# A new layout of the PSUM banks in three attentions, residual blocks by fp32r products, and four smaller moves in a Flamingo-like block

## The chip, the cores and the metric

One Trainium2 chip, all 8 cores. Each core computes one batch element of the whole block; nothing is exchanged. Engines of a core: TensorE (PE), VectorE (DVE), ScalarE (ACT), GpSimd (POOL) and SyncE (SP), which only issues DMAs. The metric is the device time of the slowest core in microseconds.

## The reference, cut to what matters

```python
x = x + tanh(g_xattn[0]) * L0_xattn(layernorm(x), ctx, ctx, mask, Wq, bq, ...)   # 16 heads of 16
x = x + tanh(g_ffn[0])   * L0_ffn(layernorm(x), ...)
x = x + tanh(g_xattn[1]) * L1_xattn(layernorm(x), ctx, ctx, Wq, bq, ...)
x = x + tanh(g_ffn[1])   * L1_ffn(layernorm(x), Wg, bg, W1, W2)
# L0_ffn: h = x + attention(rmsnorm(x));  h + moe(rmsnorm(h)): 8 swiglu experts 256-512-256, top 2
# L1_ffn: 8 LoRA experts of rank 64 with gelu, top 2, softmax of the two gates
# attention: softmax(q k^T / 4) v, then @ Wo.T + bo
```

Shapes per core: x and ctx 512 x 256, fp32. Products are made from fp32r high and low parts: three products (high x high, low x high, high x low) where full accuracy is needed.

## The kernel before

Five stages in sequence: attention 0 (cross, masked), attention 1 (self, inside the first FFN), the experts ("swiglu"), attention 2 (cross), the LoRA block. Every engine has its own written-out program; semaphores tie them.

**An attention** projects K and Q, then walks over 46 steps (`STEPS`). Heads go in pairs (`PAIRS` = 8), the two heads of a pair (`SIDES`) in the two halves of the array's rows; a pair takes four steps, one per tile of 128 keys or queries (`NT`).

- Step i < 32: TensorE scores two units (queries x keys) into two PSUM banks `M_BANK` (`score_alone`, L817, three-part products of the first two pairs; `score`, L833, from stacked rows). VectorE takes the maximum of each bank (L1365), and `maxed` counts. `M_BACK` says how many units back the bank was last used; TensorE waits for that one's maximum (`wait_for_bank`). The first 12 units go over four banks (0 to 3), the others over three (0 to 2).
- At steps 5, 9, ... 33 (`N_AT`) TensorE transposes a pair's maxima ("N", L708), which GpSimd has split in parts (`split_max`), ScalarE (the last VectorE) copies them, and a DMA puts them into the stacked operand of the queries.
- Eight steps later (`LAG`) TensorE scores the unit again, transposed and with the maximum subtracted (`score_again`, L862), into `E_BANK` (3, 4, 6 in turn; from unit 52 on four banks). ScalarE makes the exps (L1150).
- Two steps later again (`PV_AT`) TensorE multiplies probs by values (`weigh`, L911). Two pairs fill one bank, then ScalarE copies it (`copy_out`, L1104, at `O_COPY_AT`). The banks alternate: `PV_BANKS` = (5, 7, 5, 7). N and the projections of V (L694) and bias (B, L702) use banks 7 and 5 as well, so N, V and B wait for each other's copies.
- Closing, steps 35 to 45: "O" transposes the weighed sums (L714), VectorE normalizes, "OT" transposes back (L718), ScalarE or VectorE copies to `o_t`, "Y" is the output product (L725) in banks 0 and 1. Before Y these banks get the residual (`add_residual`, L881, one fp32 product with the unit matrix for each of two blocks, steps 37 and 40) and the first half of the output product (`add_first_chunk`, L890).
- `keep_clock` (L868) writes products of the unit matrix with itself that nobody reads. `WARM_CLOSING` = 2 of them stand before the last O, the last OT and the first Y. Each shows as two instructions.

**LoRA block:** logits ("L", L735), their transposition by a product ("LT", L741), gating by a chain on VectorE, transposed gates ("GT", L746), four blocks of first-layer products (`experts_in`, L978, six products each), spread of the gates over ranks (L1005), gelu, second layer (L987, L1016).

**Start:** SP issues the DMAs of constants, x, context, mask and weights in that order.

Of the kernel before, what the change touches and what calls it, by code (L numbers as in the profile page):

```python
# [11 lines left out]
F32 = mybir.dt.float32  # L12
# [63 lines left out]
O_COPY_AT = [PV_AT[2 * g + 1][-1] + 1 for g in range(NG)]  # L76
# [15 lines left out]
M_BACK = [min((b for b in range(1, u + 1) if M_BANK[u - b] == M_BANK[u]), default=None) for u in range(UNITS)]  # L92

# [114 lines left out]
def build(nc, ins, out_d):  # L208
# [30 lines left out]
    def const(name, rows=slice(0, P)):  # L239
# [50 lines left out]
    exp_early = sb("exp_early", [P, 1])  # L290

# [40 lines left out]
        "const_loaded ctx_loaded x_loaded mask_loaded lora_loaded")  # L332
    bias_loaded = sems("first_bias_loaded second_bias_loaded")
# [101 lines left out]
    def _(sp):  # L435
# [84 lines left out]
    def _(pool):  # L520
# [48 lines left out]

        def split_max(layer, i):  # L570
# [26 lines left out]
        for i in range(PAIRS):  # L597
# [5 lines left out]
            if i in (2, 3, 4):  # L603
                split_weight(2, i - 2)

# [27 lines left out]
        for i in range(PAIRS):  # L633
# [3 lines left out]
            if i in (2, 3):  # L637
                split_lora(i - 2)
        for q in range(NQ // 2):
# [8 lines left out]
    def _(pe):  # L648
        def task(stage, kind, i, piece=None):
# [53 lines left out]
            elif kind == "N":  # L703
                pe.wait_ge(max_split, PAIRS * stage + i + 1)
                done = [g for g in range(NG) if PV_BANKS[g] == x_bank[k] and PV_AT[2 * g + 1][-1] < N_AT[i]]
                if done:
                    pe.wait_ge(pv_taken, NG * stage + done[-1] + 1)
# [41 lines left out]
        def attention(layer):  # L749
# [7 lines left out]
            for i in range(STEPS):  # L757
# [8 lines left out]
                if i in WARM_STEPS[layer]:  # L766
                    keep_clock(WARM_STEPS[layer][i])
# [6 lines left out]
                for kind, k, _ in during[layer].get(i, ()):  # L774
                    if (kind, k) in (("O", NG - 1), ("OT", NC - 1)) or (kind, k) == ("Y", 0):
# [9 lines left out]

        def wait_for_bank(layer, i):
            backs = [u + 1 - M_BACK[u] for u in (SIDES * i, SIDES * i + 1) if M_BACK[u]]
            if backs:
                pe.wait_ge(maxed, UNITS * layer + max(backs))
# [46 lines left out]
        def score_again(layer, i):  # L836

            pair, kt = i // NT, i % NT
            if i < len(WARM_NO_WEIGHING[layer]):
                keep_clock(WARM_NO_WEIGHING[layer][i])  # L840
            if kt == 0:
                pe.wait_ge(max_loaded[pair], 16 * SIDES * (layer + 1))
            if i == 0:
                pe.wait_ge(maxed, UNITS * layer + FOUR_UNTIL)
# [7 lines left out]
            if any(E_BACK[SIDES * i + side] is None and E_BANK[SIDES * i + side] in M_BANK[FOUR_UNTIL:] for side in range(SIDES)):  # L852
# [11 lines left out]

        def keep_clock(matmuls, bank=PV_BANK):

# [6 lines left out]
        def add_residual(layer, pair):  # L873

            if pair == 0:
                pe.wait_ge(maxed, UNITS * (layer + 1))
                if CROSS[layer]:
                    pe.wait_ge(res_biased, layer // 2 + 1)
                else:
                    pe.wait_ge(kept, NT)  # L880
            pe.matmul(ps[:, x_bank[x_index[layer, "Y", pair]], :], ident, (x_res if CROSS[layer] else h_res)[:, 2 * pair:2 * pair + 2, :],  # L881
                      start=True, stop=False)
# [8 lines left out]

        def weigh(layer, pair, kt):
# [4 lines left out]
            if kt == 0:  # L897
                if pair == 0:
                    pe.wait_ge(v_set, 2)
                if pair % 2 == 0:  # L900
                    after(pe, pv_taken, NG * layer + pair // 2 - 1)
                    behind = max(i for i in range(PAIRS) if N_AT[i] < PV_AT[pair][0])
                    if behind in N_BY_DVE:
# [655 lines left out]
```

## Time and profile before

| | |
|---|---|
| three runs | 421.26 us median (419.75 to 447.78) |
| profiled execution | 421.28 us, span of its slowest core 419.4 us |
| cores | 416.0 to 419.4 us, granted clock 0.999 to 1.000 |
| busy share of the span | PE 96%, DVE 69%, ACT 49%, POOL 30% |
| chain that ended last | PE 89%, DVE 5%, DMA 2%, ACT 2%, issue 2% |
| page's clock row | 9 in all 40 slices |

PE is the time in matmuls, PEld the weight loads that overlap them; as loads are issued ahead, the start of a PEld row shows best when TensorE came to a group. A row of the timeline merges like instructions in sequence. Its bracket gives the engine's idle time ahead of it and what ended it. Stages by time: attention 0 to 92 us, attention 1 to 175, experts to 317, attention 2 to 394, LoRA to the end.

### The profile page before, as it was taken

What the parts mean: (1) busy time and instruction counts of PE and PEld (TensorE: products, weight loads), DVE (VectorE), ACT (ScalarE), POOL (GpSimd) and SP (SyncE); (2) the same over time, 40 slices, a digit from 0 to 9 for tenths busy, and PEclk for the clock granted to TensorE, in tenths of its full rate; (3) what the DMA queues carried; (4) which work ended last, traced back from release to release, by engine and by line L of the source; (5) the groups of instructions that cost most, each with busy time, mean ns of one, the idle gap of its engine ahead of it and who ended that gap; (6) DMA issues with size and microseconds to landing.
All of it is one profiled execution on the core that took longest, in us unless ns stands there. A gap on an engine that the chain in (4) does not pass through costs nothing.

```text
span 419.4 us, 7287 instructions; the slowest of 8 cores (416.0 to 419.4 us)
## 1 busy us (share of the span) xinstructions
PE 402.2 (96%) x2734; PEld 273.1 (65%) x2734; DVE 287.5 (69%) x548; ACT 204.5 (49%) x383; POOL 125.5 (30%) x146
## 2 busy tenths in 40 slices
PE   3999999999999999999999999999999999999997
PEld 3756333487544335878888888888898553334966
DVE  3686998236979952568867777777766889962546
ACT  1623888724168886546242333332211348885142
POOL 2400532004133102454554563645220116000002
PEclk9999999999999999999999999999999999999999
DMA  7295300401741000920043141200223500000001
GB/s 179 64 189 156 128 3 2 152 8 58 182 111 32 3 2 11 341 101 3 0 152 107 45 150 32 120 2 0 102 67 90 152 2 5 3 4 0 2 2 50
DMA packets 10918, 29.47 MB, mean 70 GB/s; under 512 B 1764, under 2 KB 2660, under 8 KB 9860
## 3 DMA queue, kind: packets, MB, share of 16 engines
q1 hardware_dynamic: 9496, 25.31, 20.1%
q10 hardware_dynamic: 1388, 3.70, 2.9%
q8 instruction: 22, 0.36, 0.4%
q14 instruction: 12, 0.10, 0.1%
HBM read 18.52 MB, written 0.52 MB: 45 GB/s over the span
## 4 chain that ended last, share of the span: by engine, by line
PE 89%; DVE 5%; DMA 2%; ACT 2%; issue 2%; SPq 0%; DVEq 0%; ACTq 0%
PE ps L931 21%; PE ps L911 13%; PE ps L948 11%; PE ps L862 8%; PE ps L833 8%; PE ps L868 5%; PE ps L817 4%; PE ps L682 4%; PE ps L694 2%; DMA h_res<-in_ctx 2%; DVE neg_max L1365 2%; PE ps L666 2%; PE ps L714 2%; PE ps L881 2%; PE ps L725 1%
## 5 line engine op out<-in xcount | busy, mean ns | idle before, releaser
L1365 DVE TENSOR_REDUCE neg_max<-ps 128x1 f32<-128x512 f32 x192 | 122.9, 685 | 20.1 <-PE ps L833 11.3
L1150 ACT ACTIVATE probs<-ps 128x512 f32<-128x512 f32 x192 | 104.1, 599 | 29.7 <-PE ps L862 29.3
L911 PE MATMUL ps<-probs,v_aug 128*32 128x256 f32 x768 | 61.3, 391 | 0.0
L1184 ACT ACTIVATE o_t<-ps 128x512 f32<-128x512 f32 x32 | 19.1, 598 | 81.3 <-PE ps L931 81.3
L931 PE MATMUL ps<-x_part,stacks 128*128 128x512 f32 x192 | 46.6, 392 | 0.0
L931 PE MATMUL ps<-x_part,odd_space 128*128 128x512 f32 x192 | 46.5, 391 | 0.0
L862 PE MATMUL ps<-stacks 50*128 50x512 f32 (+1 forms) x192 | 44.5, 457 | 1.3 <-ACT probs L1150 1.3
L576 POOL CAST max_parts<-neg_max 128x8 fp32r<-128x8 f32 x24 | 4.6, 190 | 125.1 <-DVE neg_max L1365 125.1
L868 PE MATMUL ps<-consts 128*128 128x128 f32 x242 | 36.5, 292 | 3.6 <-DMA consts<-in_consts 3.6
L931 PEld LDWEIGHTS ps<-x_part,stacks 128*128 128x128 f32 x192 | 35.1, 188 | 7.2 <-ACT x_part L1049 0.2
L931 PEld LDWEIGHTS ps<-x_part,odd_space 128*128 128x128 f32 x192 | 35.1, 188 | 6.7
L868 PEld LDWEIGHTS ps<-consts 128*128 128x128 f32 x242 | 32.8, 203 | 7.8 <-DMA consts<-in_consts 3.6
L833 PE MATMUL ps<-stacks 48*128 48x512 f32 (+1 forms) x144 | 35.8, 492 | 1.4 <-DVE neg_max L1365 1.1
L833 PEld LDWEIGHTS ps<-stacks 48*128 48x128 f32 (+1 forms) x144 | 13.6, 183 | 30.4 <-DVE neg_max L1365 26.5
L911 PEld LDWEIGHTS ps<-probs,v_aug 128*32 128x32 f32 x768 | 15.1, 108 | 25.7 <-ACT probs L1150 14.3
L862 PEld LDWEIGHTS ps<-stacks 50*128 50x128 f32 (+1 forms) x192 | 18.4, 183 | 16.0 <-ACT probs L1150 6.1
L948 PEld LDWEIGHTS ps<-stacks,qk_part 128*128 128x128 f32 x192 | 25.0, 191 | 1.6 <-POOL qk_part L621 0.4
L948 PE MATMUL ps<-stacks,qk_part 128*128 128x256 f32 x192 | 25.6, 283 | 0.0
L948 PE MATMUL ps<-odd_space,odd_hid 128*128 128x256 f32 x128 | 25.1, 282 | 0.0
L817 PE MATMUL ps<-qk_part,odd_space 64*128 64x512 f32 x144 | 22.9, 425 | 1.3 <-DVE neg_max L1365 0.8
L948 PEld LDWEIGHTS ps<-odd_space,odd_hid 128*128 128x128 f32 x128 | 20.8, 191 | 0.5
L1434 DVE TENSOR_TENSOR o_raw<-o_t,ps 128x512 f32<-128x512 f32 x16 | 11.0, 688 | 14.0 <-PE ps L931 14.0
(172 smaller groups left out, 581.6 us busy)
## 6 DMA issues: line engine op xcount, KB each, us to landing
stacks<-qk_part SPq DMA_DIRECT2D x68, 128.0 KB, 3.0
probs<-in_exp_w SPq DMA_DIRECT2D x5, 1536.0 KB, 7.0
raw<-in_exp_w SPq DMA_DIRECT2D x2, 1536.0 KB, 8.1
w_raw<-in_att_w ACTq DMA_DIRECT2D x6, 256.0 KB, 2.8
raw<-in_exp_w ACTq DMA_DIRECT2D x1, 1536.0 KB, 6.6
raw<-in_lora_w SPq DMA_DIRECT2D x2, 512.0 KB, 4.1
w_raw<-in_att_w SPq DMA_DIRECT2D x3, 256.0 KB, 8.2
wo<-in_att_w SPq DMA_DIRECT2D x3, 256.0 KB, 3.3
```

The costliest lines, as they stand in the source:

```text
L682: last = pe.matmul(out, w_part[wp][:, m, c, tile(i)], data[ap][:, c, :], start=(n, c) == (0, 0), stop=(n, c) == (K_PIECES - 1, NC - 1))
L817: last = pe.matmul(banks[side], q_alone[at, pair, qp, t * P:t * P + P], qk_part[at, 1, kp, 0, :], start=n == 0 and not MASKED_LAYER[layer] ...
L833: pe.matmul(ps[:, M_BANK[SIDES * i + side], :], q_stack[at, pair, t * P:t * P + P], k_stack[at, pair, :], start=True, stop=True).then_inc( ...
L862: pe.matmul(ps[:, E_BANK[SIDES * i + side], :], k_stack[at, pair, kt * P:kt * P + P], q_stack[at, pair, :], start=True, stop=True).then_in ...
L868: pe.matmul(ps[:, bank, 0:P], ident, ident, start=True, stop=True)
L911: last = pe.matmul(ps[at:at + VW, PV_BANKS[pair // 2], cols], v_aug[:, kt, SIDES * pair + side, :], probs[:, (NT * pair + kt) % PROBS, sid ...
L931: last = pe.matmul(dst[:, f % 2, :], part(e, wp, which)[:, c * FF + f * P:c * FF + f * P + P], x_part[ap][:, c, :], start=k == 0, stop=k == 5)
L948: last = pe.matmul(ps_y[:, t % 2, 0:D], hid_part[e % 2][ap][:, f, t * P:t * P + P], part(e, wp, 2)[:, f * D:f * D + D], start=k == 0, stop ...
L1150: act.activation(probs[:, slot, side, :], ps[:, E_BANK[SIDES * e + side], :], ACT.Exp, scale=SCALE).then_inc(exped, 1)
L1184: act.activation(silu[:, f % 2, :], ps_g[:, f % 2, :], ACT.Silu).then_inc(silu_made, 1)
L1365: dve.tensor_reduce(neg_max[:, pair % 2, side, t:t + 1], ps[:, M_BANK[SIDES * i + side], :], AX.X, ALU.max, negate=True).then_inc(maxed, 1)
L1434: dve.tensor_tensor(hid[f % 2][:, :], silu[:, f % 2, :], ps_u[:, f % 2, :], ALU.mult)
```

## The change

- Scores and N share a ring of four banks (0, 1, 2, 5), each user taking the next bank in order of issue: two units a step, N in between. Everyone waits for the user four places back (`wait_for_ring`), a score bank for its maximum, an N bank for ScalarE's copy. So N, like the units, holds a place.
- Probs by values go to bank 7 alone. The first weighing of a group waits for the copy of the group before, the very first for the last V or B. `copy_out` of the first three groups moves one step earlier in ScalarE's program, behind the first of the two exps of that step instead of ahead of both.
- Each residual block is two fp32r products (high and low part, `res_part`, with an fp32r unit matrix) instead of one fp32 product. GpSimd makes the parts (`split_residual`) after pair 6 of attention 0 and pair 5 of the others; `gate_wo(0)` moves behind pair 7.
- The unit products before the last O and the last OT go; those before Y stay. The unit products of the early steps write to other banks.
- LoRA: two products of the first expert block move behind LT, two of the last one ahead of GT.
- The DMA of x is issued ahead of that of the constants.

```diff
 N_AT = [NT * i + 5 for i in range(PAIRS)]
-O_COPY_AT = [PV_AT[2 * g + 1][-1] + 1 for g in range(NG)]
+O_COPY_AT = [PV_AT[2 * g + 1][-1] + (g == NG - 1) for g in range(NG)]
...
-PV_BANK = 5
-PV_BANKS = (5, 7, 5, 7)
-N_BANK = [7, 7, 7, 7, 5, 5, 7, 7]
+SPARE_BANK = 3
+PV_BANK = 7
 O_BANK = 5
 X_BANK = 7
-FOUR_UNTIL = 12
-M_BANK = [(0, 1, 2, 3)[u % 4] if u < FOUR_UNTIL else (0, 1, 2)[u % 3] for u in range(UNITS)]
...
+M_RING = (0, 1, 2, 5)
+RING_ORDER = []
+for _i in range(max(N_AT) + 1):
+    if _i < SCORE_STEPS:
+        RING_ORDER += [("M", SIDES * _i + _side) for _side in range(SIDES)]
+    if _i in N_AT:
+        RING_ORDER.append(("N", N_AT.index(_i)))
+RING_BANK = {user: M_RING[k % len(M_RING)] for k, user in enumerate(RING_ORDER)}
+RING_BACK = {user: RING_ORDER[k - len(M_RING)] if k >= len(M_RING) else None for k, user in enumerate(RING_ORDER)}
...
+        sp.dma_start(x_res[:, :, :], tiles_of(ins["x"])).then_inc(x_loaded, 16)
         sp.dma_start(consts[:, 0:CONST_FIRST], ins["consts"][:, 0:CONST_FIRST]).then_inc(const_loaded, 16)
-        sp.dma_start(x_res[:, :, :], tiles_of(ins["x"])).then_inc(x_loaded, 16)
...
+        def split_residual(layer):
+            source = x_res if CROSS[layer] else h_res
+            pool.tensor_copy(ident_fast, ident).then_inc(res_high, 1)
+            pool.tensor_copy(res_part[0], source[:, :, :]).then_inc(res_high, 1)
+            pool.wait_ge(res_high, 2 * layer + 2)
+            pool.tensor_tensor(res_part[1], source[:, :, :], res_part[0].bitcast(F32), ALU.subtract).then_inc(res_split, 1)
...
             if i == 6:
+                pool.wait_ge(res_biased, 1)
+                split_residual(0)
+            if i == 7:
                 gate_wo(0)
...
             elif kind == "O":
-                pe.wait_ge(pv_taken, NG * stage + max(i, NG - 2) + 1)
+                pe.wait_ge(pv_taken, NG * stage + i + 1)
...
-                    if (kind, k) in (("O", NG - 1), ("OT", NC - 1)) or (kind, k) == ("Y", 0):
+                    if (kind, k) == ("Y", 0):
                         keep_clock(WARM_CLOSING, WARM_CLOSING_BANK)
...
+        def wait_for_ring(layer, users):
+            before_them = [RING_BACK[user] for user in users if RING_BACK[user]]
+            units = [u + 1 for kind, u in before_them if kind == "M"]
+            if units:
+                pe.wait_ge(maxed, UNITS * layer + max(units))
+            for kind, n in before_them:
+                if kind == "N":
+                    pe.wait_ge(x_act, x_act_of((layer, "N", n)))
...
-            pe.matmul(ps[:, x_bank[x_index[layer, "Y", pair]], :], ident, (x_res if CROSS[layer] else h_res)[:, 2 * pair:2 * pair + 2, :],
-                      start=True, stop=False)
+            for part in range(2):
+                pe.matmul(ps[:, x_bank[x_index[layer, "Y", pair]], :], ident_fast, res_part[part][:, 2 * pair:2 * pair + 2, :],
+                          start=part == 0, stop=False)
...
                 if pair % 2 == 0:
-                    after(pe, pv_taken, NG * layer + pair // 2 - 1)
+                    after(pe, pv_taken, NG * layer + pair // 2)
...
-            experts_in(0)
+            experts_in(0, (0, 1))
             task("lora", "LT", 0)
+            experts_in(0, (2,))
             experts_in(1)
             experts_in(2)
+            experts_in(3, (0,))
             task("lora", "GT", 0)
-            experts_in(3)
+            experts_in(3, (1, 2))
...
-                if i in O_COPY_AT[:NG - 1]:
-                    copy_out(layer, O_COPY_AT.index(i))
...
                         act.activation(probs[:, slot, side, :], ps[:, E_BANK[SIDES * e + side], :], ACT.Exp,
                                        scale=SCALE).then_inc(exped, 1)
+                        if side == 0 and i in O_COPY_AT[:NG - 1]:
+                            copy_out(layer, O_COPY_AT.index(i))
```

## Rows read from the trace of the kernel before

**Rows 1.** Timeline, middle of attention 0: start, us, engine, operation, count [idle before <-releaser].

```profile
50.36 0.18 PEld L833 LDWEIGHTS ps<-stacks 50*128 50x128 f32 x2 [0.51 <-DVE neg_max L1365]
...
56.05 0.18 PEld L833 LDWEIGHTS ps<-stacks 50*128 50x128 f32 x2 [0.42 <-DVE neg_max L1365]
...
56.48 0.09 PEld L708 LDWEIGHTS ps<-consts,max_parts 128*16 128x16 f32 x1 [0.25 <-issue]
...
56.69 0.18 PEld L862 LDWEIGHTS ps<-stacks 52*128 52x128 f32 x2
...
57.12 0.16 PEld L911 LDWEIGHTS ps<-probs,v_aug 128*32 128x32 f32 x8 [0.25 <-issue]
...
57.29 1.09 ACT L1150 ACTIVATE probs<-ps 128x512 f32<-128x512 f32 x2 [0.22 <-PE ps L862]
57.69 0.19 PEld L833 LDWEIGHTS ps<-stacks 50*128 50x128 f32 x2 [0.41 <-DVE neg_max L1365]
...
57.94 0.19 PEld L862 LDWEIGHTS ps<-stacks 52*128 52x128 f32 x2
...
58.23 1.97 DVE L1365 TENSOR_REDUCE neg_max<-ps 128x1 f32<-128x512 f32 x3 [0.36 <-PE ps L833]
...
61.61 0.19 PEld L833 LDWEIGHTS ps<-stacks 50*128 50x128 f32 x2 [0.48 <-DVE neg_max L1365]
```

**Rows 2.** Timeline of step 37 of attention 0, residual product and the product behind it.

```profile
79.23 0.30 PEld L881 LDWEIGHTS ps<-x_res,consts 128*128 128x128 f32 x2 [0.41 <-issue]
...
80.29 0.19 PEld L862 LDWEIGHTS ps<-stacks 52*128 52x128 f32 x2 [0.76 <-ACT probs L1150]
```

**Rows 3.** Chain of work that ended last, in order of time: start, us, what.

```profile
86.79 0.45 PE ps L868 x4
...
88.54 0.44 PE ps L868 x4
...
89.99 1.97 PE ps L725 x8
91.95 3.12 PE ps L868 x28
...
195.31 2.75 PE ps L931 x12
```

**Rows 4.** Timeline, GpSimd, end of attention 0 and middle of attention 2.

```profile
66.88 1.56 POOL L552 TENSOR_SCALAR wo<-wo,gates 128x512 f32<-128x512 f32 x1
72.13 0.19 POOL L576 CAST max_parts<-neg_max 128x8 fp32r<-128x8 f32 x1 [3.69 <-DVE neg_max L1365]
...
346.03 1.04 POOL L629 CAST w_part<-raw 128x1024 fp32r<-128x1024 f32 x1
347.15 2.37 POOL L631 TENSOR_TENSOR w_part<-raw,w_part 128x1024 fp32r<-128x1024 f32 x1
```

**Rows 5.** Timeline of the closing of attention 0, last weighing and its copy.

```profile
85.09 0.16 PEld L911 LDWEIGHTS ps<-probs,v_aug 128*32 128x32 f32 x8 [0.76 <-issue]
...
85.80 0.60 ACT L1104 ACTIVATE w_raw<-ps 128x512 f32<-128x512 f32 x1 [2.24 <-PE ps L911]
```

**Rows 6.** Timeline of the openings of attention 0, 1 and 2.

```profile
31.28 0.97 PE L694 MATMUL ps<-w_part,c_part 128*128 128x256 f32 x6 [0.36 <-ACT gates_t L1063]
...
115.73 0.50 PE L833 MATMUL ps<-stacks 48*128 48x512 f32 x2 [0.87 <-DVE neg_max L1365]
...
338.64 0.50 PE L833 MATMUL ps<-stacks 48*128 48x512 f32 x2 [0.22 <-DVE neg_max L1365]
```

**Rows 7.** Timeline of the LoRA block, the transposing product of the logits.

```profile
402.28 0.96 PEld L741 LDWEIGHTS ps<-consts,x_norm 16*128 16x128 f32 x8 [0.35 <-issue]
```

**Rows 8.** Timeline of the start.

```profile
3.61 3.35 PE L868 MATMUL ps<-consts 128*128 128x128 f32 x14 [3.61 <-DMA consts<-in_consts]
6.92 1.40 DVE L1223 BATCH_NORM_STATS2 stats<-x_res 128x6 f32<-128x256 f32 x4 [6.92 <-DMA x_res<-in_x]
...
10.06 1.94 PE L661 MATMUL ps<-consts,h_res 128*128 128x128 f32 x8 [3.10 <-DMA h_res<-in_ctx]
```

More of the change, by code:

```diff
@@ L290, in build @@
     exp_early = sb("exp_early", [P, 1])
+    res_part = [odd_space[:, 1, i * NT * D:(i + 1) * NT * D].rearrange("p (t d) -> p t d", t=NT) for i in range(2)]
+    ident_fast = odd_space[:, 1, 2 * NT * D:2 * NT * D + P]
     flat = lambda t: t.rearrange("p a b -> p (a b)")
@@ L766, in attention @@
                 if i in WARM_STEPS[layer]:
-                    keep_clock(WARM_STEPS[layer][i])
+                    keep_clock(WARM_STEPS[layer][i], SPARE_BANK)
                 if 0 <= i - LAG < SCORE_STEPS:
@@ L784, in attention @@
                         add_first_chunk(layer, t)
+        def wait_for_ring(layer, users):
[6 more added lines that the diff above has]
+                    pe.wait_ge(x_act, x_act_of((layer, "N", n)))
         def wait_for_bank(layer, i):
-            backs = [u + 1 - M_BACK[u] for u in (SIDES * i, SIDES * i + 1) if M_BACK[u]]
-            if backs:
-                pe.wait_ge(maxed, UNITS * layer + max(backs))
+            wait_for_ring(layer, [("M", SIDES * i + side) for side in range(SIDES)])
         def score_alone(layer, i):
@@ L851, in score_again @@
             last_unit = SIDES * i + SIDES - 1
-            if any(E_BACK[SIDES * i + side] is None and E_BANK[SIDES * i + side] in M_BANK[FOUR_UNTIL:] for side in range(SIDES)):
+            if any(E_BACK[SIDES * i + side] is None and E_BANK[SIDES * i + side] in M_RING for side in range(SIDES)):
                 pe.wait_ge(maxed, UNITS * (layer + 1))
@@ L890, in add_first_chunk, with x_bank_free @@
             pe.matmul(out_tile(layer, t), o_t[:, 0, t * P:t * P + P], wo[:, layer, 0, :], start=False, stop=False)
+        def x_bank_free(layer):
+            early_tasks = [task for task in order if task[0] == layer and task[1] in ("V", "B") and task[3] == X_BANK]
+            return (x_act, x_act_of(early_tasks[-1][:3])) if early_tasks else (x_act, x_act_of((layer, "K", 1)))
         def weigh(layer, pair, kt):
@@ L899, in weigh @@
                     pe.wait_ge(v_set, 2)
+                    pe.wait_ge(*x_bank_free(layer))
                 if pair % 2 == 0:
-                    after(pe, pv_taken, NG * layer + pair // 2 - 1)
-                    behind = max(i for i in range(PAIRS) if N_AT[i] < PV_AT[pair][0])
-                    if behind in N_BY_DVE:
-                        pe.wait_ge(x_dve, x_dve_of((layer, "N", behind)))
-                    else:
-                        pe.wait_ge(x_act, x_act_of((layer, "N", behind)))
+                    after(pe, pv_taken, NG * layer + pair // 2)
             cols = slice(pair % 2 * QH, pair % 2 * QH + QH)
@@ L910, in weigh @@
                     at = VW * (SIDES * half + side)
-                    last = pe.matmul(ps[at:at + VW, PV_BANKS[pair // 2], cols], v_aug[:, kt, SIDES * pair + side, :],
+                    last = pe.matmul(ps[at:at + VW, PV_BANK, cols], v_aug[:, kt, SIDES * pair + side, :],
                                      probs[:, (NT * pair + kt) % PROBS, side, QH * half:QH * half + QH],
@@ L972, in lora, with experts_in @@
             LOW_ORDER = (0, 2, 1, 3)
-            def experts_in(q):
-                k = 0
-                for c in range(NC):
-                    for wp, ap in PASSES:
+            def experts_in(q, products=(0, 1, 2)):
+                for n in products:
+                    wp, ap = PASSES[n]
+                    for c in range(NC):
                         last = pe.matmul(ps_h[:, q, :], l1_part[wp][:, c, q * P:q * P + P], x_part[ap][:, c, :],
-                                         start=k == 0, stop=k == 5)
-                        k += 1
-                last.then_inc(h_made, 1)
+                                         start=(n, c) == (0, 0), stop=(n, c) == (2, NC - 1))
+                if products[-1] == 2:
+                    last.then_inc(h_made, 1)
             def experts_out(q):
```

28 lines of the change are left out of this document (16 added, 12 removed).

## The prediction

> **What bounds the kernel now.** I read the cores first (416.0 to 419.4 us, no die apart), then the page's busy shares and its chain of work that ended last, then the chain in order of time, and last the timeline inside each stage. PE is busy 96% of the span and carries 89% of the chain; VectorE is busy 69% and carries 5%. The average hides that the attention loops are shared by three engines. In a step of the middle of a loop TensorE issues two score products for the maxima (call them M), two score products for exp (E) and eight probs-by-values products (W); every fourth step also transposes maxima (N). Their starts show the spacing: N to E 0.21 us, E to W 0.43, W to M 0.57, M to E 0.25, M to N 0.43 [rows 1]. So TensorE alone needs 0.25 + 0.43 + 0.57 = 1.25 us for a step and 0.43 + 0.21 + 0.43 + 0.57 = 1.64 with N, and 3 x 1.25 + 1.64 = 5.39 for a pair of heads (four steps). The pair from 56.05 to 61.61 took 5.56, the pair from 50.36 to 56.05, with a copy of a finished weighing bank by ScalarE in it, 5.69 [rows 1]. VectorE reduces one score bank in 1.97 / 3 = 0.66 us, a step in 1.3, and sat 0.36 idle after the N step [rows 1]: today M may not start until the first bank of the step just before is reduced, so TensorE can get no lead from which the long N step could be covered. ScalarE is as near: from E to its exp 0.60, from the exp to the next E 0.65 [rows 1], a cycle of 1.25 that the three E banks set and the change leaves alone. The three engines need 1.25, 1.25 and 1.3 us, so freeing one of them can't give much.
>
> Outside the loops TensorE is the bound nearly everywhere: closings, projections and experts run without gaps, so a product taken out there is time gained.
>
> All sums are against the profiled execution, 421.28 us, whose span is 419.4 with 1.9 around it. The median of the three runs is 421.26, the same, so nothing is rescaled.
>
> **Residual products.** Three attentions add two residual blocks each, as fp32 products with 512 columns. One takes from 79.23 to 80.29, 1.06 us [rows 2]. In its place stand two fp32r products with 512 columns; twelve such products take 2.75 us, 0.229 each [rows 3], so 0.46. Gain 0.60 x 6 = 3.6 us. In those steps ScalarE waits for TensorE, so all of it reaches the path. Bounds: 3.0 (0.56 for the two, if their weight loads show) to 3.6.
>
> GpSimd has to split the residual for it: a copy of ident, a cast of 128x1024 and a subtraction of 128x1024. Rows of the same size took 1.04 and 2.37 us, with ident some 3.7 [rows 4]. What hides it is the gap in which it waits for VectorE's maxima: in layer 0 from 66.88 (the wo scaling, moved behind) to 72.13, 5.2 us [rows 4]. If it came late, the split of the last maxima would be, and then N, the loads of the maxima and E behind it. It costs nothing while a pair takes over some 4.5 us. The residual is wanted only at step 37.
>
> The Trainium skill ("GPSIMD Engine Reference", on its SBUF interfaces) says that GpSimd shares them with VectorE, and that it is two-input VectorE work that suffers. VectorE's reductions here have one input, out of PSUM, so the sum stands without it.
>
> **Closing.** After the last weighing TensorE goes first chunk, unit products, O, first chunk, unit products, OT, unit products, output. The first two groups of unit products go. They show 0.45 us each on the chain [rows 3]. Does something else wait in their place? O needs ScalarE's copy: weighing at 85.09, copy 85.80 to 86.40 [rows 5], and the two chunks end at 86.79 [rows 3], so O can follow at once. OT needs VectorE's normalization of that O, which moves with it and by the spacing comes within 0.1 us of TensorE. Gain 0.9 a layer, 2.7 in all; bounds 1.5 to 2.7.
>
> **Openings.** N no longer shares bank 7 with V and B, and M waits for older reductions. Of the gaps seen today I count those that this frees: 0.36 before V in layer 0, 0.87 before M of step 8 in layer 1, 0.22 before the same in layer 2 [rows 6]. But N takes a place in the ring of four. In the step after N, M must wait for the first unit of the step before, in the first such step one unit more than today (0.66 [rows 1]), which in layer 1 takes back about half of the 0.87. For VectorE- or ScalarE-bound waits that go as well (N behind V in layer 1, M of step 7 in layer 2) I add 0.5. Sum 0.36 + 0.4 + 0.22 + 0.5 = 1.5; bounds 0.5 to 2.2.
>
> **Loops.** Without the M wait a pair could come down from 5.56 to 5.39, 0.17; five and a half pairs a layer, 0.9. Since the ScalarE cycle is equally tight I take 0.5 a layer, bounds 0 to 0.9. Against it stands the price of one weighing bank. The first W of the next two pairs now waits for the copy, and the copy sits between the two exps of a step. From W to the copy 0.71, the copy 0.60 [rows 5], 0.1 to be seen: the next W at 1.41 behind the last, where TensorE would be there at 0.57 + 0.25 + 0.43 = 1.25. The second exp and all behind it slip by about 0.5, ScalarE's idle share of a step is 0.1 to 0.2, so E of the step after next is late by 0.35 in all. Today a copy costs 5.69 - 5.56 = 0.13. That is 0.22 more for two copies a layer, and the third, in a step without M where today nothing waits, costs about 0.4: 0.84. Net loss 0.84 - 0.5 = 0.35 a layer, 1.0 in all; bounds: gain 2.7 (waits gone, copies at no more than today's price) to loss 4.5 (nothing from the ring, a copy at 0.8).
>
> **LoRA.** Two of six products of the first expert block go behind LT, 2 x 0.229 = 0.46 [rows 3]. LT was queued behind them at 402.28 [rows 7], with its logits read by ScalarE before. The gating chain starts 0.46 sooner. GT moves before only a third of the last block, so that the spread product has four products of that block ahead of it instead of six, while VectorE copies GT. Gain 0.5; bounds 0.2 to 0.6.
>
> **x first.** x and constants swap places in SP's queue; the context behind them lands as before. Unit products start when the constants land, today at 3.61, and take 3.35 [rows 8]. With x ahead the constants land about where x does today, 6.92, and the unit products end at 10.3, where the first context transposes start today at 10.06 [rows 8]: 0.2 lost. But there is no idle time between them any more. The 14 unit products ran at 3.35 / 14 = 0.239 us, while 28 later ones take 3.12, 0.111 each [rows 3], and the eight transposes at 10.06 take 0.24 each [rows 8]: by spacing that is the lower of the two levels, 1.2 and 2.4 GHz, though the granted clock of those stretches reads 1.00. If the higher level comes sooner, some of transposes and first projections shrink; weights and ScalarE copies then bound. I take a gain of 0.3; bounds 0.3 lost to 1.0 gained.
>
> The Trainium skill ("TensorE: Matmul & The Clock Gate", What's actually happening) has it that "the default state is throttled, and activity releases the throttle". The slow spacing after the idle stretch agrees with it. By that rule the new order gains at the start, and thinner closings are a risk.
>
> **Sum.** -3.6 - 2.7 - 1.5 + 1.0 - 0.5 - 0.3 = -7.6: 421.3 - 7.6 = 413.7 us, 1.8% faster. Two per cent, about what a measurement of this kernel can tell from no change, ends at 412.8.
>
> **Rivals.**
> Free loop (0.22): the copies hide behind the first exp and TensorE runs at its own pace. For it: VectorE's idle 0.36 and TensorE's waits on maxima [rows 1]. Against it: ScalarE's cycle. It turns the 1.0 loss into a gain of up to 2.7: 410.0 to 412.5.
> Costly handover (0.17): copy and N queue behind exps, the copy costs 0.8 to 0.9, the ring brings nothing. For it: ScalarE's narrow slack. 9 x 0.5 = 4.5 more: 417 to 419.
> Handover above all gains (0.03), the rival on the other side: one weighing bank, nine handovers. Slower than before from 0.37 + 7.6 / 9 = 1.2 us each; at a whole N step, 1.64, it would be 9 x 1.27 = 11.4 more: 425. Against it: W to copy to W adds up to 1.41 against 1.25 [rows 5].
> Clock (0.04): with the unit products out, VectorE and ScalarE waits are idle time, and TensorE falls to the lower level before the output. Output 1.97 [rows 3], the last OT and the next first transposes, some 4.2 us a layer, would double: 12.6 more, 426. It decides from 7.6 us of full-rate work. Against it: the gaps left are under 0.3 us, and the granted clock is 1.00 throughout.
> That the change doesn't do what it says: N in the ring leaves the wait as it is after each N step, so the four banks are four in half the steps only. That is in my 0.5.
>
> **How the numbers follow.** My forecast has 0.54, own range 412.0 to 415.6, about a fifth of it under 412.8: 0.11. Faster by over 2%: 0.22 + 0.11 = 0.33. Slower by over 2% (429.7) needs the clock at its worst: 0.02. Within: 0.65. Low 411.0 leaves out the best third of the free loop (0.08), high 417.8 the worse half of the costly handover and the last two (0.09 + 0.07).
>
> **What would show it.** Residual: L881's successor in pairs 0.46 apart, GpSimd done before its last maxima. Closing: last weighing to output 0.9 shorter. Loops: pairs without copy 5.4 to 5.5, VectorE idle longer but TensorE's waits on maxima gone except after N; W waiting for ScalarE's copy, about 0.17, three times a layer, and E after it. LoRA: last expert block to output unchanged, LT 0.46 earlier. Start: unit products up to the first transposes. The prediction is wrong if pairs with a copy exceed 5.9, if the residual steps stay ScalarE-bound, or if the spacing of products doubles in a closing.

## The result and the profile after

The changed kernel takes 415.03 us (median of 10 runs, 414.07 to 415.49); the kernel before, beside it, 421.06. The ratio is 0.9873, 95% interval 0.986 to 0.9887: 1.3% faster, which is within 2%. Ratios, intervals and counts of cores, here and below, leave out executions in which one die lay over 1% behind the other or which were over 1.5% above the fastest of their kernel. The prediction was 413.7 with a range of 411.0 to 417.8.

The page of the profiled execution (414.67 us), beside 419.4 us of span before:

```profile
span 412.7 us, 7279 instructions; the slowest of 8 cores (411.2 to 412.7 us)
...
PE 394.8 (96%) x2710; PEld 269.1 (65%) x2710; DVE 286.9 (70%) x548; ACT 204.8 (50%) x383; POOL 137.0 (33%) x155
...
PE 88%; DVE 5%; ACT 3%; issue 2%; DMA 1%; ACTq 0%; POOL 0%; SPq 0%; DVEq 0%; POOLq 0%
...
L1400 DVE TENSOR_REDUCE neg_max<-ps 128x1 f32<-128x512 f32 x192 | 121.9, 685 | 18.8 <-PE ps L866 9.6
...
L944 PE MATMUL ps<-probs,v_aug 128*32 128x256 f32 x768 | 61.3, 391 | 2.1 <-ACT w_raw L1139 1.1
...
L866 PE MATMUL ps<-stacks 48*128 48x512 f32 (+1 forms) x144 | 35.7, 492 | 0.0
```

The shares are those of before. What changed is small and in the last two rows. TensorE has no idle time ahead of M, the scores for the maxima (L866), any more (1.4 us before, most of it behind VectorE's maxima). W, probs by values (L944), now has idle time behind ScalarE's copy, three times 0.38 us of it in the third copies. With 7.6 us forecast and 6 got, the work is to find each piece. I followed the starts of the same products through both traces (core 7 before, core 6 after). The table has, for each stretch between two such products, by how much it grew (+) or shrank (-); three figures are the three attentions:

| stretch | forecast, us | between the two traces, us |
|---|---|---|
| start, up to the first score product | -0.3 | -1.58 |
| openings, up to the first W (three) | -1.5 | -0.13, -0.72, -0.29 |
| loops with two copies | -0.2 | -0.46, -0.27, -0.31 |
| third copy | +1.2 | +0.44, +0.44, +0.45 |
| residual, six pairs | -3.6 | -0.79, -0.78, -0.79 |
| closing, last W to output | -2.7 | -0.67, -0.66, -0.66 |
| output of layer 1 to the experts | 0 | +0.66 |
| LoRA | -0.5 | -0.55 |
| sum, up to the spread products | -7.6 | -6.7 |

Each profile shows its slowest core, and the kernel before spreads its cores at the start: their first score products begin at 16.46 to 19.84 us, mean 17.89, after the change at 16.04 to 18.26, mean 17.27. On a mean core the start therefore gave 0.6, not 1.6, and the sum is 5.7; the mean of the eight spans fell by as much, from 417.6 to 411.9. The other rows hardly depend on the core: for the three openings the means of the eight cores are -0.16, -0.64 and -0.30.

**Loops.** TensorE, then ScalarE, in the middle of attention 0, a pair of heads with a copy and one without:

```profile
49.89 0.50 PE L866 MATMUL ps<-stacks 50*128 50x512 f32 x2
...
55.64 0.50 PE L866 MATMUL ps<-stacks 50*128 50x512 f32 x2
...
61.09 0.49 PE L866 MATMUL ps<-stacks 50*128 50x512 f32 x2
```

```profile
50.02 0.60 ACT L1139 ACTIVATE o_raw<-ps 128x512 f32<-128x512 f32 x1
50.52 1.57 ACT L1183 ACTIVATE probs<-ps 128x512 f32<-128x512 f32 x3
```

The pair without a copy takes 61.09 - 55.64 = 5.45 us (5.56 before [rows 1]), the one with it 5.75 (5.69). A copy costs 0.3 instead of 0.13. Both answer to the steps of the prediction, 5.4 to 5.5 for a pair without a copy and 0.35 for a copy.

**The third copy.** Timeline behind the last M of attention 0, TensorE and ScalarE:

```profile
71.32 0.64 PE L944 MATMUL ps<-probs,v_aug 128*32 128x256 f32 x8
...
72.77 0.64 PE L944 MATMUL ps<-probs,v_aug 128*32 128x256 f32 x8 [0.38 <-ACT w_raw L1139]
...
73.77 0.64 PE L944 MATMUL ps<-probs,v_aug 128*32 128x256 f32 x8
```

```profile
72.03 0.60 ACT L1139 ACTIVATE w_raw<-ps 128x512 f32<-128x512 f32 x1
```

From W to W it is 1.45, of which 0.38 are spent waiting for the copy; the next such step, without a copy, takes 1.00.

**Residual and closing.** TensorE in step 37 of attention 0, then the closing:

```profile
76.93 0.64 PE L944 MATMUL ps<-probs,v_aug 128*32 128x256 f32 x8
77.50 0.73 PE L913 MATMUL ps<-odd_space 128*128 128x512 f32 x2
78.17 0.50 PE L896 MATMUL ps<-stacks 52*128 52x512 f32 x2
```

```profile
82.58 0.64 PE L944 MATMUL ps<-probs,v_aug 128*32 128x256 f32 x8
...
84.55 1.03 PE L922 MATMUL ps<-wo,o_t 128*128 128x256 f32 x4
84.75 0.26 DVE L1331 RECIPROCAL rec<-ps 128x16 f32<-128x16 f32 x1 [2.58 <-PE ps L739]
85.04 0.42 DVE L1333 TENSOR_TENSOR x_norm<-ps,rec 128x256 f32<-128x256 f32 x1
85.58 0.42 PEld L743 LDWEIGHTS ps<-consts,x_norm 128*128 128x128 f32 x4 [0.41 <-issue]
...
86.80 1.97 PE L750 MATMUL ps<-wo,o_t 128*128 128x256 f32 x8
```

The two fp32r products hold TensorE from 77.50 to 78.17, 0.67 us, where the fp32 one took 1.06 [rows 2]: a gain of 0.39, not 0.60. From the last weighing to the output product it is 86.80 - 82.58 = 4.22, where it was 89.99 - 85.09 = 4.90 [rows 3, rows 5]. In the closing the four chunk products need 0.86 us to the next product (seen below, where the unit products are put back), so OT (L743) could start at 84.55 + 0.86 = 85.41; it starts at 85.6, behind VectorE's normalization, which ends at 85.46. So part of the time of the unit products taken out had covered a wait for VectorE.

**Ahead of the experts.** VectorE, GpSimd and TensorE at the norm:

```profile
167.45 0.84 DVE L1267 TENSOR_TENSOR small<-mean_var 128x4 f32<-128x4 f32 x1
```

```profile
162.04 6.23 POOL L634 TENSOR_TENSOR stacks<-raw,stacks 128x512 fp32r<-128x512 f32 x5 [1.02 <-ACT stacks L1124]
```

```profile
170.60 1.46 PE L693 MATMUL ps<-consts,x_norm 128*128 128x128 f32 x8 [1.40 <-DVE x_norm L1280]
```

A VectorE operation on 4 columns takes 0.84 us and ends at 168.29, just behind the last of GpSimd's five multiplications at 168.27. On all eight cores it takes 0.82 to 0.84. In the kernel before it takes 0.18 or 0.19 on all eight. There the two rows are:

```profile
172.62 0.18 DVE L1232 TENSOR_TENSOR small<-mean_var 128x4 f32<-128x4 f32 x1
```

```profile
166.55 6.24 POOL L610 TENSOR_TENSOR stacks<-raw,stacks 128x512 fp32r<-128x512 f32 x5 [1.42 <-ACT stacks L1089]
```

The multiplications ended at 172.79, with the operation, so there was nothing to wait out. The change moved the norm 5.2 us earlier and the multiplications only 4.5.

**Start and openings.** TensorE at the start:

```profile
6.22 3.35 PE L902 MATMUL ps<-consts 128*128 128x128 f32 x14 [6.22 <-DMA consts<-in_consts]
9.37 1.91 PE L688 MATMUL ps<-consts,h_res 128*128 128x128 f32 x8
...
11.93 1.17 PE L693 MATMUL ps<-consts,x_norm 128*128 128x128 f32 x8
```

The kernel before had, for the same eight products as the last row:

```profile
12.64 1.92 PE L666 MATMUL ps<-consts,x_norm 128*128 128x128 f32 x8
```

The openings after the change, TensorE and then ScalarE:

```profile
32.03 0.98 PE L721 MATMUL ps<-w_part,c_part 128*128 128x256 f32 x6 [0.67 <-ACT v_aug L1093]
...
109.40 0.97 PE L850 MATMUL ps<-qk_part,odd_space 64*128 64x512 f32 x6 [0.39 <-DVE neg_max L1400]
...
112.01 0.40 PE L866 MATMUL ps<-stacks 48*128 48x512 f32 x2
```

```profile
29.67 1.88 ACTq L389 DMA_DIRECT2D stacks<-gates_t  x2
31.60 0.38 ACT L1093 ACTIVATE v_aug<-ps 128x256 f32<-128x256 f32 x1 [1.95 <-issue]
```

The idle 3.10 us ahead of the context transposes are gone [rows 8], and the eight products behind them take 1.17 instead of 1.92: TensorE comes to full spacing sooner. The idle 0.36 and 0.87 are gone too [rows 6]. In attention 1 a new wait of 0.39 stands ahead of a score group behind N, the half that the prediction had N's place in the ring take back. And in attention 0 the V product behind the freed one now waits 0.67 for ScalarE's copy of V, which stands in ScalarE's queue behind the issue of two loads, 1.88 us long.

### The profile page after: what moved, and what is told of

Same layout as the page of the kernel before. It is cut to its first block, busy times and chain, and to the rows that moved or that the text cites. A ratio compares the mean times of both kernels' runs of the same rounds, so it can differ in the third digit from the quotient of the medians.

```text
span 412.7 us, 7279 instructions; the slowest of 8 cores (411.2 to 412.7 us)
## 1 busy us (share of the span) xinstructions
PE 394.8 (96%) x2710; PEld 269.1 (65%) x2710; DVE 286.9 (70%) x548; ACT 204.8 (50%) x383; POOL 137.0 (33%) x155
## 4 chain that ended last, share of the span: by engine, by line
PE 88%; DVE 5%; ACT 3%; issue 2%; DMA 1%; ACTq 0%; POOL 0%; SPq 0%; DVEq 0%; POOLq 0%
PE ps L964 21%; PE ps L944 12%; PE ps L981 11%; PE ps L896 8%; PE ps L866 7%; PE ps L902 5%; PE ps L709 4%; PE ps L850 3%; DVE neg_max L1400 2%; PE ps L739 2%; PE ps L750 1%; PE ps L922 1%; PE ps L1011 1%; PE ps L721 1%; PE ps L693 1%
## 5 line engine op out<-in xcount | busy, mean ns | idle before, releaser
L944 PE MATMUL ps<-probs,v_aug 128*32 128x256 f32 x768 | 61.3, 391 | 2.1 <-ACT w_raw L1139 1.1
L902 PE MATMUL ps<-consts 128*128 128x128 f32 x218 | 32.6, 293 | 6.2 <-DMA consts<-in_consts 6.2
L866 PE MATMUL ps<-stacks 48*128 48x512 f32 (+1 forms) x144 | 35.7, 492 | 0.0
L902 PEld LDWEIGHTS ps<-consts 128*128 128x128 f32 x218 | 28.9, 203 | 10.1 <-DMA consts<-in_consts 6.2
L944 PEld LDWEIGHTS ps<-probs,v_aug 128*32 128x32 f32 x768 | 15.4, 107 | 26.5 <-ACT probs L1183 14.0
L866 PEld LDWEIGHTS ps<-stacks 48*128 48x128 f32 (+1 forms) x144 | 13.4, 183 | 26.9 <-DVE neg_max L1400 23.9
```

Of the source, the lines that this page charges most:

```text
L866: pe.matmul(ps[:, M_BANK[SIDES * i + side], :], q_stack[at, pair, t * P:t * P + P], k_stack[at, pair, :], start=True, stop=True).then_inc( ...
L902: pe.matmul(ps[:, bank, 0:P], ident, ident, start=True, stop=True)
L944: last = pe.matmul(ps[at:at + VW, PV_BANK, cols], v_aug[:, kt, SIDES * pair + side, :], probs[:, (NT * pair + kt) % PROBS, side, QH * half ...
```

## The experiments

Most executions of the changed kernel lie within 0.7 us of its median, and it (415.03) wasn't timed beside its edits, which ran on three chips; so small differences rest on the traces. The chips are alike: the cores of the kernel before whose clock didn't fall average 417.4, 417.0 and 417.0 us on the three. Where nothing else is said, a kernel below is an edit of the changed one.

**Constants first.** The two loads of x and the constants change places in SP's queue.

```diff
-        sp.dma_start(x_res[:, :, :], ...).then_inc(x_loaded, 16)
         sp.dma_start(consts[:, 0:CONST_FIRST], ...).then_inc(const_loaded, 16)
+        sp.dma_start(x_res[:, :, :], ...).then_inc(x_loaded, 16)
```

> The changed kernel with the constants loaded before x again, nothing else. Theory one (the gain at the start is that of the slowest core alone): over the eight cores the first score product came 0.6 us earlier on average in the changed kernel and 1.6 us earlier on the slowest one (19.84 to 18.26), so the time rises by 0.6 to 1.6 us, to 415.6 to 416.6, and the first C product starts after an idle time again. Theory two (the prediction's term): 0.3 us, so 415.3.

415.97 us, +0.94; the first score products come at 18.14 on average (17.27 with x first) and at 19.72 at the latest (18.26). That is in theory one's span. But it has two parts. The three runs in which no core's clock fell have a median of 415.58, 0.55 above the changed kernel; the three in which one core's did, 416.40. In the profiled run it was core 4, by stretch (us; busy of PE, PEld, DVE, ACT, POOL; granted clock, DMA share, GB/s):

```profile
8.00:12.00 4.00, 2.67 (x15) 2.13 (x15) 3.62 (x19) 2.77 (x5) 0.00 (x0) 0.73 0.55 175
12.00:16.00 4.00, 4.00 (x15) 3.37 (x15) 2.75 (x5) 1.76 (x4) 3.70 (x3) 0.50 0.10 22
16.00:20.00 4.00, 3.67 (x16) 2.66 (x14) 2.54 (x4) 2.01 (x3) 1.32 (x6) 0.92 0.20 55
```

TensorE had been idle for 2.29 us ahead of the context transposes, which began at 8.89. That core's span is 414.6, 0.8 above the next one.

**Unit products behind x.** The same, and the first unit products wait for x: `if kind == "C": pe.wait_ge(x_loaded, 16)`.

> The kernel of the experiment with the constants ahead of x, in which the first unit products wait for x as well. With the constants ahead of x, each core's first C product came after an idle time of 1.0 to 2.6 us, and on core 4 the granted clock then was 0.73 between 8 and 12 us and 0.50 between 12 and 16 (span 414.6, the others 411.0 to 413.8); with x first there was an idle time of at most 0.3 us and no such row. Theory one (the idle time ahead of C is what makes the clock fall, the order of the loads isn't): the unit products end as C begins, no core shows a clock under 0.999, and the time is that of the changed kernel, 415.0, give or take 0.3. Theory two (the order of the loads itself is the gain, as C or the norm waits for x): the time stays at 415.6 to 416.6.

415.67 us. No core shows a fall (0 of 40, against 3 of 48 with the constants first and no wait), as theory one has it: the idle time, and not the order of the loads, would be what goes with the fall. With counts so small that is likely, not shown. The time stays in theory two's span. x, as the second load, lands at 6.0 to 7.2 us on the eight cores, where the constants as the second load (in the changed kernel) land at 4.8 to 6.2; the unit products fill 3.33 behind it, and the first score products come at 18.47 on average. So loading x first is what starts the unit products early enough.

**x first alone**, in the kernel before.

> The kernel before with x loaded ahead of the constants, nothing else. Theory one (the prediction's term, an idle time at the start cut on every core): 0.3 to 0.6 us off each core. Theory two (the idle time ahead of C also lets the clock fall on some cores): the slowest core loses more, 1 to 1.6 us, and granted clocks of 0.992 vanish from the spans of the cores; clocks of 0.98 and under stay if they come from another place.

422.95 us (12 runs) beside 425.06 of the kernel before on that chip, ratio of the compared runs 0.9996, interval 0.994 to 1.0052: no difference can be told. The cores at full clock average 416.9 beside 417.0, 0.2 us less, under theory one's 0.3 to 0.6. The small falls (mean clock 0.985 to 0.998) nearly vanish, from 17 of 80 cores on that chip to 2 of 72. The large ones (under 0.985) stay, 2 of 80 and 4 of 72, as theory two says of clocks from another place. The profiled run has two of these, cores 1 and 5. Both fell in the opening of layer 1, for some 17 us; core 5:

```profile
114.00:116.00 2.00, 2.00 (x11) 1.21 (x10) 0.96 (x3) 1.53 (x4) 0.99 (x1) 0.70 0.89 242
116.00:118.00 2.00, 2.00 (x8) 1.50 (x8) 0.65 (x2) 1.05 (x3) 0.00 (x0) 0.50 0.08 26
```

**The kernel before again**, for that place. The two runs were for its trace.

> The kernel before once more, for its trace: in its runs beside the experiments about three cores in ten had a granted clock of 0.90 to 0.996 and spans of 419 to 427 us or more, in the changed kernel none of 96. Theory one: a clock that falls at the start, after the idle time ahead of C (a core of 0.992 is 2 us longer), and in longer stretches behind it. Theory two: the falls sit at another wait of TensorE, such as the two openings that the new bank plan shortened, or at the closing. The rows of the granted clock by stretch tell them apart, if the profiled core has one; otherwise this stays open.

Its profile has two cores with a fall. Core 0 (span 423.6, the others' median 417.2), in stretches of 2 us, as above, and the TensorE row ahead of it:

```profile
114.00:116.00 2.00, 2.00 (x12) 1.23 (x11) 1.22 (x2) 1.20 (x3) 1.80 (x3) 0.94 0.62 210
116.00:118.00 2.00, 1.96 (x8) 1.12 (x7) 1.29 (x2) 0.59 (x3) 0.00 (x0) 0.50 0.33 122
...
130.00:132.00 2.00, 2.00 (x16) 0.68 (x12) 1.13 (x3) 0.93 (x3) 0.00 (x0) 0.50 0.00 0
132.00:134.00 2.00, 2.00 (x20) 0.47 (x15) 1.35 (x3) 1.41 (x3) 0.98 (x4) 0.79 0.00 0
```

```profile
113.35 0.51 PE L833 MATMUL ps<-stacks 48*128 48x512 f32 x2 [0.88 <-DVE neg_max L1365]
```

So theory two for the long falls: this one begins some 2 us behind the wait of 0.88 for VectorE in layer 1's opening, the very wait that the new bank plan takes away, and holds TensorE at 1.2 GHz for 17 us, which costs that core 6. Core 3 fell at the start, as theory one says (0.68 between 8 and 12 us, behind 2.85 us of idle time), and again here, for 7 us. The profile shown before the prediction had the wait and no fall: the wait doesn't always bring it.

**Residual in fp32 again**, without GpSimd's splits.

```diff
-                split_residual(0)
...
-            for part in range(2):
-                pe.matmul(ps[...], ident_fast, res_part[part][...], start=part == 0, stop=False)
+            pe.matmul(ps[...], ident, (x_res if CROSS[layer] else h_res)[...], start=True, stop=False)
```

> The changed kernel with the residual by one fp32 identity product for each pair again, and without GpSimd's splits of it. Theory one: the six places gain 0.39 us each, as the starts of the value products show (2.05 to 1.67 and 1.62 to 1.23), so the time rises by 2.3 us, to about 417.4. Theory two (the prediction's term): 0.60 each, 3.6 us, 418.6. If GpSimd's three splits cost something elsewhere, the rise is under 2.3.

417.26 us, +2.23, and 0.79, 0.77 and 0.78 us a layer between the starts of O(0) and O(3). Theory one; the splits cost nothing that shows.

**One product and four** in place of two. The first residual block leaves out the low part and the second adds it three times, so the output is off in these digits.

```diff
-            for part in range(2):
+            for n, part in enumerate(((0,), (0, 1, 1, 1))[pair]):
```

> The changed kernel with the first pair's residual by one fp32r product (the low part of the sum is left out) and the second pair's by four (the low part is added three times): the output isn't the reference's in these digits. It tells the slope from the fixed part. In the changed kernel the steps between value products that hold the two residuals are 1.67 and 1.23, and 0.39 shorter than with the one fp32 product. Theory one: each product costs its 0.23 us of streaming (its weights load under it), and some 0.2 us of the pair's 0.66 are fixed, paid once on the way between the value products of 32 columns of rows and full ones: the steps are 1.67 - 0.23 = 1.44 and 1.23 + 0.46 = 1.69. Theory two: nothing is fixed, each product costs 0.33: 1.34 and 1.89.

```profile
77.70 0.49 PE L913 MATMUL ps<-odd_space 128*128 128x512 f32 x1
78.13 0.50 PE L896 MATMUL ps<-stacks 52*128 52x512 f32 x2
...
81.88 1.19 PE L913 MATMUL ps<-odd_space 128*128 128x512 f32 x4
83.00 0.40 PE L944 MATMUL ps<-probs,v_aug 128*32 128x256 f32 x1
```

One product holds TensorE 0.43 us, two 0.67, four 1.12; the steps are 1.42 and 1.69. By one and four a product costs (1.12 - 0.43) / 3 = 0.23, and 0.20 are fixed. Theory one. What the fixed part is (the change from products of 32 columns of the array to full ones and back, or the first weight load) isn't told apart.

**Unit products behind O(3) and OT(1) again.**

```diff
-                    if (kind, k) == ("Y", 0):
+                    if (kind, k) in (("O", NG - 1), ("OT", NC - 1)) or (kind, k) == ("Y", 0):
```

> The changed kernel with the unit products behind O(3) and OT(1) put back. Theory one: layers 0 and 2 lose 0.67 us each as between the starts of O(3) and Y in the two traces, and layer 1's 0.66 comes back ahead of the experts, since the norm of the expert layer then falls behind GpSimd's last multiplications there: +1.3 us, about 416.4. Theory two (the prediction's term): 0.9 a layer, 2.7 us, 417.7.

416.46 us, +1.43. From O(0) to the output each layer loses 0.68, 0.65 and 0.67 us (0.86 from the four chunks to the next product, 85.29 to 86.15, then 0.45 for the unit products), and 0.64 of layer 1's comes back ahead of the experts: there the small VectorE operation takes 0.19 again. Theory one.

**The old bank plan** with the four other parts new (four then three score banks, two for the weighing, N in bank 7 or 5).

> The bank plan of before (four, then three score banks, two for probs-by-values, copies one step later) with all four other parts of the change. It measures the new plan by itself. Theory one, from the starts of the products in the two traces: the loops give 1.0 us back, the openings about 1.1, and the third copies take 1.3, so the old plan is 0.8 us slower than the changed kernel, about 415.8. Theory two (the prediction's sum): the plan costs 1.0 us in the loops and copies and gains 1.5 in the openings, so the old plan is 0.5 slower, 415.5. Theory three: the plan is a net loss, since each copy sits in the path of the one value bank, and the old plan is under 414.5.

416.36 us, +1.33; 1.26 by the starts of the products on the profiled core. By them the old plan loses 1.6 in the openings and 1.1 in the loops, and gains 1.4 at the third copies. By the means of all eight cores it loses 1.25 in the openings, 0.95 in all. So the plan is worth the 0.8 of theory one or somewhat more: M's idle 0.87 in layer 1 is there again.

**Copies behind both exps** of their step.

```diff
-                        if side == 0 and i in O_COPY_AT[:NG - 1]:
+                        if side == 1 and i in O_COPY_AT[:NG - 1]:
```

> The changed kernel with ScalarE's copy of a finished group behind both exponentials of its step instead of behind the first. Theory one (with a single bank the next value product waits for the copy, so the time of the copy counts): the first two copies of each layer come about 0.45 us later, and so does the value product behind them: six places (the third copies too where they stand in the loop) by 0.2 to 0.45 us, +1.2 to +2.7 us. Theory two (the loop is bound by ScalarE's and VectorE's work and the copy costs its own time wherever it stands): within 0.3 us of the changed kernel.

418.38 us, +3.35, more than theory one's upper end of 2.7, which had counted six places. The W step with a copy goes from 1.45 to 1.88; at the six in the loop the step behind gains 0.07 back, at the three third copies the 0.44 is lost whole: 6 x 0.36 + 3 x 0.44 = 3.5. TensorE and ScalarE:

```profile
50.13 0.60 ACT L1139 ACTIVATE o_raw<-ps 128x512 f32<-128x512 f32 x1
...
50.88 0.64 PE L944 MATMUL ps<-probs,v_aug 128*32 128x256 f32 x8 [0.57 <-ACT o_raw L1139]
```

With one bank the copy's place is on the path, nearly one for one.

**Last group in bank 5**, free by then, with O and OT in bank 7.

```diff
-O_BANK = 5
+LAST_PV_BANK = 5
+O_BANK = 7
...
-                if pair % 2 == 0:
+                if pair == PAIRS - 2:
+                    pe.wait_ge(x_dve, x_dve_of((layer, "N", PAIRS - 1)))
+                    pe.wait_ge(maxed, UNITS * (layer + 1))
+                elif pair % 2 == 0:
```

> The changed kernel, with the last group of probs-by-values (pairs 6 and 7) in bank 5, which the scores and the last N product have left by then, and O, OT and the closing unit products changing places with it (bank 7 and 5). The third copy then isn't waited for. Theory one: the step of the third copy falls from 1.44 (as 1.00 beside it in the kernel before) to 1.0, 0.44 us for each of three layers, 1.3 us, about 413.7. Theory two: the value products of pair 6 now wait for the copy of the last N product out of bank 5 instead, and the gain is under 0.5 us in all.

414.35 us, -0.68. The third copy's step does fall to 1.00, but the next grows from 1.00 to 1.28:

```profile
71.43 0.50 PE L898 MATMUL ps<-stacks 52*128 52x512 f32 x2
71.86 0.64 PE L949 MATMUL ps<-probs,v_aug 128*32 128x256 f32 x8
72.71 0.50 PE L898 MATMUL ps<-stacks 52*128 52x512 f32 x2 [0.20 <-ACT probs L1188]
```

The copy still delays the second exp, and so E. By the trace 0.17 a layer are left, 0.5 in all: at the edge of theory two's size, not theory one's 1.3, and by another wait than theory two named.

**GpSimd's last two splits behind the norm.**

```diff
+            if at == 2 * NC - 1:
+                pool.wait_ge(normed, 3 * NT)
```

> The changed kernel, in which GpSimd holds back the last two multiplications that split expert 0's weights until VectorE has finished the norm ahead of the experts. Theory one (VectorE's small operation on two operands of SBUF waits out GpSimd's burst, 0.84 us where it took 0.18): it takes 0.18 again, the experts start 0.66 us sooner, and the time falls by 0.6 to 0.7, to about 414.4. Theory two: the late splits are then what the first expert's products wait for, and nothing is gained or some is lost.

414.40 us, -0.63. Theory one, by the row:

```profile
167.61 0.17 DVE L1268 TENSOR_TENSOR small<-mean_var 128x4 f32<-128x4 f32 x1
```

The operation takes 0.17 us again, and between the output of layer 1 and the experts the trace is 0.67 shorter.

**Both together.**

> The two edits of the last group's bank and of the held back splits together. Theory one (the two places are one behind the other on the path): the gains add, 1.3 and 0.66, so 413.0. Theory two: the first moves the norm against GpSimd's burst again, and the sum is smaller than the parts.

413.76 us, -1.27: the measured parts (0.68 and 0.63) add up, as theory one says. It misses theory one's 413.0 because the first was worth half of its forecast. It is the fastest version.

## Why the prediction was right or wrong

The time lies in the range, 1.3 us above the forecast, and within 2%, as the larger chance had it. Several terms missed, on both sides, so that the total came out near is in part luck.

- **Residual: mis-sized term.** "Two fp32r products with 512 columns ... so 0.46. Gain 0.60 x 6 = 3.6." I took the spacing from the middle of a long row of products [rows 3] for two that stand alone, against a whole hold of 1.06. The pair holds TensorE 0.67, with 0.20 fixed; 2.3 were gained, below even the bound of 3.0. That the splits hide was right: without them nothing else moved.
- **Closing: mis-sized, and a place not looked at.** 2.0 came out instead of 2.7. The step that was off is that VectorE's normalization "comes within 0.1 us of TensorE": OT waits 0.2 us for it, and its unit products had covered that. The bounds (from 1.5) allowed for it. Of the 2.0, layer 1's 0.66 were lost again ahead of the experts. The step that failed there is "VectorE's reductions here have one input, out of PSUM, so the sum stands without it": it looked at the loops only, and the norm's small operation (L1267) has two inputs out of SBUF. It took 0.84 us instead of 0.18. The Trainium skill ("SBUF — State Buffer", SBUF: two separate sides) has the pair of ports that both engines use as "an exclusive lock, not a bandwidth split", held for a whole instruction; the 0.84 that end with GpSimd's multiplication agree with it, and so do the 0.17 once two multiplications are held back.
- **Openings: mis-sized a little.** 1.1 between the traces instead of 1.5, and 1.25 by the old bank plan put back. Layer 1 went as said, the 0.87 gone and 0.39 taken back, but freeing V in layer 0 only brought it to ScalarE's queue.
- **Loops**: mechanism right, size off. Pairs, copy price and third copy came as forecast, within 0.1 each; the two-copy loops gained 1.0 instead of the 0.2 of the sum. I had taken 0.5 a layer for the ring and 0.44 for two copies; by the pairs two copies cost 2 x (0.30 - 0.13) = 0.34 more than before, and so the ring brought about 0.7. The net of loops and copies was a loss of 0.3, not 1.0.
- **LoRA**: 0.55 between the traces, 0.5 forecast. No run undid this move alone.
- **x first: mis-sized.** 0.3 forecast, 0.9 measured with the constants put first again, near the upper bound of 1.0. Some 0.55 of it, by the runs without a fall, goes with the mechanism that I named, no idle time and full spacing sooner. The rest is a clock that falls on one core in half of the runs, and the time is that of the slowest core; I had read one core in one profile. In the kernel before the same edit took only 0.2 off the undisturbed cores.
- **Rivals.** Free loop fell: every copy still costs. Handover above all gains fell: a copy costs 0.3 to 0.45, not 1.2. Costly handover fell in this kernel, but the copy behind both exps shows how near it was: one exp later, the time is 418.4, in its range. The clock rival fell: no core of the changed kernel has a mean clock under 0.999. It had the sign wrong as well: I looked for falls that the change would bring, and with it the falls at two places are gone. By the table 3.0 us were missing (residual 1.3, closing 0.7, norm 0.7, openings 0.4) and 2.0 came on top (start 1.3, loops and copies 0.7): the total is nearer than its parts because they cancel. The largest surplus, the start, hangs on which core was the slowest in each profile.

## What to carry to other kernels

A product's price in a sum is its whole hold at its own place, with its fixed part; the spacing inside a long row is only its slope. When a stage is moved earlier, look at what GpSimd does at the new time wherever VectorE reads two operands of SBUF, down to operations on four columns. With one bank for a handover, the copy's place between ScalarE's other operations is on TensorE's path nearly one for one.

## What the runs showed of the hardware that was not expected

The granted clock falls on single cores, and in the traces kept it falls at two places of this kernel: at the start (two cores) and in the opening of layer 1 (four cores). In the 25 runs of the kernel before that were compared beside the experiments, 47 of 200 cores had a mean granted clock under 0.999, and in 21 runs the slowest core was one of them. With x first and the new bank plan (the changed kernel and the seven edits that keep both) it was none of 392. With only x first it was 6 of 72, with x first and the old banks 2 of 40, with the new banks and the constants first 3 of 48. The long falls, a mean clock under 0.985, were 11 of 200, 4 of 72, 0 of 40 and, with the new banks, none in any order of the loads. A fall at the start costs its core about 2 us, a long one in layer 1's opening 6 to 7.

Each place has an idle TensorE ahead of it: 2.3 or 2.9 us at the start, 0.4 and 0.9 us a few us apart in the opening. With the new banks the opening has waits of 0.37 and 0.39, and no core fell there. That the small falls go with the order of the loads is shown by their counts (36 of 200 before, 2 of 72 with only x first); that the idle time is the reason rests on the wait on x (0 of 40 against 3 of 48), which is few. That the long falls go with the old banks is seen in the counts, though the 0 of 40 of one kernel with old banks shows how rare they are, and no run took away that one wait alone. The Trainium skill ("TensorE: Matmul & The Clock Gate", A second HAM failure mode: psum-queue depth-cycling) tells of a kernel in which short idle times behind PSUM banks let the clock swing between its two levels. The layer 1 opening, where TensorE waits for a score bank, agrees in what precedes the fall; here it is one fall of 7 to 17 us and not a swing.

The change is worth more on a chip where the kernel before falls often. On one of the three chips every one of its seven compared runs had a core with a fall, and their median is 426.45 us. The changed kernel wasn't timed there, but its edit with GpSimd's splits held back, 0.6 us faster, has a ratio of 0.9736 (0.9681 to 0.9791) to them. By that my estimate for the change itself on that chip is 2.5%, beside the 1.3% of the first comparison.
